# The left tokens' down-projection as two products of 96 features, one on each half of the array's columns

## What was changed

The left tokens' product of each chunk becomes two. Both take 48 columns of weights. The first covers features 0 to 95 and writes rows 0 to 47 of the bank; the second covers features 96 to 191 and writes rows 64 to 111 of the same bank, on the other half of the array's columns. VectorE adds the two halves to the residual with an operation each, and the counts that SyncE waits for grow by one.

```diff
--- before.py
+++ after.py
@@ -262,6 +262,8 @@
         def passes(c0, c1, x):
             return split_passes(w0_hi[:, c0:c1], w0_lo[:, c0:c1], w1_hi[:, c0:c1], w1_lo[:, c0:c1], *x)
 
+        LEFT_HALVES = ((0, slice(0, DIM // 2)), (FEAT, slice(DIM // 2, DIM)))
+
         CLEARED = sum(len(images) for images in KEY_IMAGES) + 1
 
         @block.sync
@@ -301,9 +303,9 @@
             stack_up(1)
             sp.wait_ge(out_ready[0], 1)
             sp.dma_start(out[0], h_out[:, 0:2]).then_inc(stored, 16)
-            sp.wait_ge(out_ready[1], 1)
+            sp.wait_ge(out_ready[1], 2)
             sp.dma_start(out_left, h_out[0:LEFT_ROWS, LEFT_SLOT]).then_inc(stored, 16)
-            sp.wait_ge(out_ready[1], 3)
+            sp.wait_ge(out_ready[1], 4)
             sp.dma_start(out[1], h_out[:, 2:4]).then_inc(stored, 16)
             sp.wait_ge(stored, 16 * (GROUPS + 1))
 
@@ -784,8 +786,13 @@
             transposed_lo(1, 1, xt2, FOUR[1][2], FOUR[1][3])
             dve.wait_ge(down_mm[0], 1)
             add_tiles(slice(0, 2), FOUR[0][2], h_out, h1, out_ready[0])
-            for k, (slots, bank) in enumerate(((LEFT_TILE, FOUR[0][3]), (slice(2, 3), FOUR[1][2]), (slice(3, 4), FOUR[1][3]))):
-                dve.wait_ge(down_mm[1], k + 1)
+            dve.wait_ge(down_mm[1], 1)
+            for first_row, features in LEFT_HALVES:
+                nc.vector.tensor_tensor(h_out[0:LEFT_ROWS, LEFT_SLOT, features],
+                                        banks[first_row:first_row + LEFT_ROWS, FOUR[0][3], 0:DIM // 2],
+                                        h1[0:LEFT_ROWS, LEFT_SLOT, features], ALU.add).then_inc(out_ready[1], 1)
+            for k, (slots, bank) in enumerate(((slice(2, 3), FOUR[1][2]), (slice(3, 4), FOUR[1][3]))):
+                dve.wait_ge(down_mm[1], k + 2)
                 add_tiles(slots, bank, h_out, h1, out_ready[1])
 
         @block.tensor
@@ -1025,8 +1032,13 @@
                 if g == 0:
                     tiles = ((rows, first, FOUR[0][2], 0), (rows, second_tile, FOUR[0][2], DIM))
                 else:
-                    tiles = ((P, slice(0, P), FOUR[0][3], 0), (rows, first, FOUR[1][2], 0),
-                             (rows, second_tile, FOUR[1][3], 0))
+                    for first_row, features in LEFT_HALVES:
+                        last = nc.tensor.matmul(banks[first_row:first_row + LEFT_ROWS, FOUR[0][3], 0:DIM // 2],
+                                                hid[g][:, c, 0:LEFT_ROWS], w2_sb[:, c, features],
+                                                start=(c == 0), stop=(c == HC - 1), skip_group_check=True)
+                    if c == HC - 1:
+                        last.then_inc(down_mm[g], 1)
+                    tiles = ((rows, first, FOUR[1][2], 0), (rows, second_tile, FOUR[1][3], 0))
                 for rows, cols, bank, at in tiles:
                     last = nc.tensor.matmul(banks[0:rows, bank, at:at + DIM], hid[g][:, c, cols], w2_sb[:, c],
                                             start=(c == 0 and at == 0), stop=(c == HC - 1), skip_group_check=True)
```

## What the kernel has to compute

```python
def _L0_ffn_ref(x, in_weight, in_bias, out_weight):
    xt = x.reshape(-1, in_weight.shape[1])                       # 192 features
    h = gelu(einsum('td,hd->th', xt, in_weight) + in_bias)       # 768 hidden
    out = einsum('th,ho->to', h, out_weight)                     # down-projection, 192 features
    return out.reshape(*lead, out_weight.shape[1])
...
h = concatenate([tok_ref(x), txt], axis=1)       # 36 patches + 32 text tokens an image
h = h + attn_ref(layernorm(h), ...)
h = h + _L0_ffn_ref(layernorm(h), ...)
```

## Where the time went without the edit

| | |
|---|---|
| Time, median of 3 runs (lowest to highest) | 84.94 us (84.31 to 85.0) |
| Profiled execution: its time, its span on the slowest core | 85.06 us, 83.3 us |
| Spans of the 8 cores | 81.7 to 83.3 us |
| Granted TensorE clock | 1.000 (one core 0.997) |
| TensorE matmul busy | 74.8 us (90%) |
| VectorE, ScalarE, GpSimd busy | 46.6, 36.8, 24.9 us |
| Down-projection of group 1, TensorE records | 36, 326 ns mean each |

### Its profile

One profiled execution on the slowest core, in us unless ns is written; L12 is line 12 of the kernel. 1 busy time (PEld: TensorE's weight loads), 2 busy tenths in 40 slices (PEclk: granted clock), 3 DMA queues, 4 the chain that ended last, 5 costly groups with the idle time before them and its releaser, 6 DMA issues.

```text
span 83.3 us, 1984 instructions; the slowest of 8 cores (81.7 to 83.3 us)
## 1 busy us (share of the span) xinstructions
PE 74.8 (90%) x790; PEld 67.2 (81%) x790; DVE 46.6 (56%) x127; ACT 36.8 (44%) x92; POOL 24.9 (30%) x60
## 2 busy tenths in 40 slices
PE   2999925998999999999989999979999999999960
PEld 2999915887788676778877998859999979999950
DVE  4860486072884789297699945684832945100040
ACT  0500060329597346796388237176293133534000
POOL 5988089507795008404000600030000040000000
PEclk9999999999999999999999999999999999999999
DMA  0989999940027556766420000000000000200003
GB/s 6 253 205 276 320 289 300 250 161 11 12 52 174 129 119 140 164 143 151 102 55 0 8 0 0 0 0 8 0 0 0 0 0 8 94 0 0 0 2 110
DMA packets 3291, 7.38 MB, mean 89 GB/s; under 512 B 929, under 2 KB 1362, under 8 KB 3282
## 3 DMA queue, kind: packets, MB, share of 16 engines
q1 hardware_dynamic: 3136, 7.22, 32.5%
q10 hardware_dynamic: 146, 0.03, 0.2%
HBM read 3.92 MB, written 0.43 MB: 52 GB/s over the span
## 4 chain that ended last, share of the span: by engine, by line
PE 65%; DMA 12%; DVE 8%; ACT 7%; SPq 3%; issue 2%; DVEq 0%
DMA second<-x_second 12%; PE banks L1031 11%; PE banks L1016 9%; PE banks L959 7%; PE banks L887 6%; DVE bounds L634 4%; PE banks L856 4%; PE banks L946 4%; PE banks L895 4%; PE banks L980 4%; PE banks L815 3%; ACT context L468 2%; PE banks L832 2%; PE banks L929 2%; PE banks L916 2%
## 5 line engine op out<-in xcount | busy, mean ns | idle before, releaser
L634 DVE TENSOR_REDUCE bounds<-banks 91x12 f32<-91x768 f32 (+1 forms) x12 | 10.9, 949 | 3.3 <-PE banks L887 3.2
L325 POOL TENSOR_TENSOR rstd<-var_eps,pow_tile 128x1 f32<-128x1 f32 (+2 forms) x6 | 4.0, 678 | 23.4 <-DVE var_eps L586 23.4
L688 DVE TENSOR_TENSOR h<-banks,h 128x384 f32<-128x384 f32 (+2 forms) x7 | 2.9, 439 | 11.2 <-PE banks L1031 8.9
L1016 PE MATMUL banks<-qk_hi,up_hi 128*128 128x256 f32 (+1 forms) x36 | 8.9, 319 | 0.0
L812 PE MATMUL banks<-qk_lo 128*128 128x256 f32 x28 | 6.1, 377 | 1.5 <-DVE qk_lo L711 1.5
L461 ACT ACTIVATE qp<-banks 128x272 f32<-128x272 f32 x12 | 4.1, 399 | 7.1 <-PE banks L930 7.1
L959 PEld LDWEIGHTS banks<-context,qp 128*68 128x68 f32 x96 | 6.3, 142 | 0.9 <-issue 0.8
L959 PE MATMUL banks<-context,qp 128*68 128x34 f32 x96 | 6.3, 227 | 0.5 <-ACT context L468 0.5
L812 PEld LDWEIGHTS banks<-qk_lo 128*128 128x128 f32 x28 | 5.2, 268 | 1.5 <-DVE qk_lo L711 1.5
L1031 PE MATMUL banks<-w_sb,front 128*128 128x192 f32 x36 | 6.3, 326 | 0.0
L887 PE MATMUL banks<-proj,qk 32*91 32x128 f32 (+1 forms) x144 | 5.4, 279 | 0.7 <-ACT qk L433 0.3
(11 more groups left out here) (115 smaller groups left out, 168.4 us busy)
## 6 DMA issues: line engine op xcount, KB each, us to landing
stack<-qk_hi SPq DMA_DIRECT2D x16, 102.0 KB, 2.2
front<-front_x SPq DMA_DIRECT2D x3, 368.0 KB, 5.2
stack<-qk_lo SPq DMA_DIRECT2D x8, 102.0 KB, 2.2
up_raw<-w_t SPq DMA_DIRECT2D x1, 768.0 KB, 13.2
w_sb<-w SPq DMA_DIRECT2D x1, 576.0 KB, 10.8
w_raw<-w_qk SPq DMA_DIRECT2D x1, 384.0 KB, 8.3
second<-x_second SPq DMA_DIRECT2D x1, 384.0 KB, 10.2
w_raw<-w_vo SPq DMA_DIRECT2D x1, 384.0 KB, 11.1
```

The costliest lines, as they stand in the source:

```text
L325: nc.gpsimd.tensor_tensor(rstd[n][:, at], var_eps[n][:, at], pow_tile[:, at], ALU.pow).then_inc(rstd_ready, 1)
L634: nc.vector.tensor_reduce(bounds[g][0:rows, t, s * QUAD:s * QUAD + HEADS].rearrange("p (a h) -> p a h", a=2), banks[0:rows, 2 * s:2 * s + ...
L1016: last = nc.tensor.matmul(banks[:, UP_BANKS[g][c % ahead], 0:FFN_TOKENS[g]], wt, x, start=(n == 0), stop=(n == 4))
```

## Forecast, written ahead of the run

TensorE was taken to bound the kernel's end. From 84.94 us, plus 1.3 for shape changes, minus 0.5 for overlap, with VectorE's extra add hidden, it forecast about 85.8 us, range 84.8 to 86.9.

## Timing with the edit

Slower: a run takes 1.2% more time than it did.

| | before | after |
|---|---|---|
| Time, median of 6 runs each, one chip | 84.45 us (84.3 to 85.0) | 85.68 us (85.36 to 85.84) |
| Ratio, 95% interval | | 1.0124 [1.0094, 1.0153] |
| Spans of the 8 cores, profiled execution | 81.7 to 83.3 us | 82.9 to 83.7 us |
| Group 1, chunks 3 to 5: one chunk of down | 0.978 us (6 x 0.163) | 1.150 us |
| From group 1's attention residual to the last add, start to start, core 4 | 16.0 us | 17.0 us |

What follows compares the result with a forecast made beforehand.

Steps and rivals of the forecast that it cites:

- the start: The time of the kernel before from which the forecast's sum begins, 84.94 us.
- TensorE sets the pace at the end: At the kernel's end: TensorE starts down-projection records every 0.163 us, so its gains or losses in group 1's chunks move the end.
- The price of the shape changes: Group 1's chunks: entering column halves +0.08 us, leaving +0.14, so 0.22 us a chunk, 1.3 us for six.
- The overlap: Left tokens' pair in group 1's six chunks: side by side saves 0.98 us; half was taken, 0.5 us.
- VectorE's extra add: Final adds: two adds of 96 take about 0.5 us, +0.15, hidden because the later tiles also come later.
- The rival: Set against the experiments, group 1's chunks: no shape-change price, twice as many, shorter products cost; change 85.7 us; no chance given.

## Review

### Why the prediction was right, and where its terms were off

The forecast was 85.8 us from a start of 84.94, about +0.9 us; measured were 85.68 us, +1.24 us (1.2%) on the 84.45 us of the kernel before. The direction and the place held. That the time came so close is in part luck: two terms of the sum, with opposite signs, were 0.7 and 0.45 us too small, and the start was 0.49 us above the later median of the kernel before. A chunk in what follows is one of the six steps of group 1's down-projection: the left tokens' product or pair, then the products of the two full tiles, on TensorE.

- **TensorE sets the pace at the end: held.** The stretch from group 1's attention residual to the last add grew from 16.0 to 17.0 us (core 4 of both). A chunk grew from 0.978 to 1.150 us; six of them make 1.03 us. The other 0.2 us of the 1.24 are not located; the interval of the ratio, 0.8 to 1.3 us, allows for 1.03.
- **The price of the shape changes was taken too low.** The forecast read 0.22 us a chunk (0.08 in, 0.14 out) off the products on column halves earlier in the kernel. The real price is 0.33: with only the weights of the left tokens' one product narrowed from 128 to 48 columns, the cores with a whole clock took 1.95 us more and a chunk 1.30 us. What was missed shows in the trace of the changed kernel: the first full-width record behind the pair is 0.43 us long where the others are 0.33, and the record after it starts 0.27 us later instead of 0.163. The forecast counted the distance up to the first record's start and not this 0.1 us behind it. In the kernel before, too, the first full-width record behind the products on column halves is longer, 0.28 us where the next are 0.23. Six times 0.33 is 2.0 us, against the 1.3 of the forecast.
- **The overlap was taken too low as well, from a misread witness.** The forecast gave the halves half of the possible saving, 0.5 us, because products of 34 columns on alternating halves start 29 ns apart, which it took for their pace in series. The kernel before shows otherwise (timeline of TensorE: 48 records of 34 columns on one place of the array, then the first two on the two halves):

```profile
45.44 3.09 PE L959 MATMUL banks<-context,qp 128*68 128x34 f32 x48
...
49.04 0.25 PE L946 MATMUL banks<-v,kp 91*64 91x34 f32 x2
```

  With 68 columns of weights in one place, records of 34 columns start (3.09 - 0.23) / 47 = 0.061 us apart. On the halves they start in twos, 7 ns apart (the first two take 0.25 us together, where one alone takes 0.245), and the twos follow every 0.058 us: 29 ns is half the pace of one place, and so it was the overlap itself. The halves overlap fully in the changed kernel too: with both products of 96 features moved to the same half, a chunk was 0.16 us longer than with the change, 0.95 us for six; and with all 24 left records in one stretch they started 0.041 us apart, where on one half such records start every 0.083. The Trainium skill, page "TensorE: Matmul & The Clock Gate", section "The mechanism", says that products at different tile positions overlap; the runs agree for two column halves.
- **VectorE's extra add does not show: held.** Its two adds of 96 features take 0.54 us instead of 0.35, but the last full tiles come later too. The last add ends 0.40 us after TensorE's last record before, and 0.39 after.
- **The rival, that more and shorter products are what costs, fell.** One narrow product and two narrow products on one half gave the same chunk, 1.30 and 1.31 us. At full width, splitting does cost 0.12 us a chunk (0.978 to 1.10), but the change does not run at full width.

The main cause of the slowdown: TensorE changes the array's shape twelve times, in and out for each of the six chunks. This costs 2.0 us and the side-by-side halves return 0.95 us. The proof is the kernel that does the same 24 left records in one stretch, with one change each way: it took 0.9926 [0.9903, 0.9949] of the time before, where the change took 1.0124. The two ratios are from two chips, but on the cores with a whole clock the single stretch was 0.6 us faster than before as well, where six returns of 0.16 us and one price of 0.33 make 0.63.

### What to carry to other kernels

Packing small products side by side pays by the product and costs by the change of shape. Here one way in and out cost 0.33 us and a pair of products gave back 0.16, so a single pair between full-width products loses and a stretch of six pairs gains: count the changes in the order of issue before splitting. To read such a price from a trace, compare the starts of the full-width records on both sides, including the first record behind the change and the one after it, which is late too. To read whether halves overlap, look at single records: in every kernel here in which they did, the records of the two halves start in twos, 7 ns apart. A mean pace says little until it stands beside the pace of the same products in one place.

### What the runs showed of the hardware that was not expected

- The weight load loses its lead at a change of shape: 0.23 us without a load going in and 0.29 coming out in the kernel whose left tokens' one product had 48 columns of weights, where the loads of the kernel before run 0.13 us ahead.
- Products of 96 columns with 128 columns of weights start 0.105 us apart in the mean, with 48 columns of weights on one half 0.083.
- On the second chip, where the kernels of the experiments ran, the granted clock of cores 0 to 3 fell to 0.81 in the last microseconds of the kernel with the left products in one stretch. The windows of core 0 (columns: stretch, length, busy time of TensorE, weight loads, VectorE, ScalarE, GpSimd, granted clock, DMA share, GB/s):

```profile
72.00:76.00 4.00, 4.00 (x28) 4.00 (x27) 0.00 (x0) 1.89 (x4) 0.00 (x0) 0.99 0.00 0
76.00:80.00 4.00, 3.73 (x36) 2.96 (x34) 1.09 (x4) 0.00 (x0) 0.00 (x0) 0.81 0.00 0
```

  TensorE had been busy throughout the 4 us ahead of the fall (4.00 of 4.00), but so it had on cores 4 to 7 of the same execution, whose clock stayed at 1.00. On that chip the kernel before had a median span of 83.1 us on cores 0 to 3, at a mean clock of 0.978 to 0.988, against 82.4 on the others; where in it the clock fell is not on record. Three kernels kept 0.99 or more in the executions compared: with the left tokens' weights narrowed, with both narrow halves in the same place, and with two products at full width. This is the likely reason why two products at full width, 0.7 us longer on the cores with a whole clock, came out level with before (1.0018). Why this chip and not the first did so stays open.
